# Expert blocks of a mixture layer: the order of VectorE's weight copies, the cut of its weight parts, and late norms and low parts moved to GpSimd

### Which function is being tuned?

```python
x = x + _L0_xattn_ref(_layernorm(x), ctx_1024)
x = x + _L0_ffn_ref(_layernorm(x), L0_ffn_w12, L0_ffn_w3, L0_ffn_gate_w)
...
def _L0_ffn_ref(x, w12, w3, gate_w):          # D = 256, H = 512, E = 8, top 2
    scores = jnp.einsum('btd,ed->bte', x, gate_w)
    topk_scores, topk_idx = jax.lax.top_k(scores, TOP_K)
    ...
    h12 = jnp.einsum('btd,ehd->bteh', x, w12)
    h1, h2 = (h12[..., :H], h12[..., H:])
    hidden = jax.nn.silu(h1) * h2
    expert_out = jnp.einsum('bteh,edh->bted', hidden, w3)
    return jnp.sum(total_probs[..., None] * expert_out, axis=-2)
```

### Which lines change?

VectorE's copy of weights `hold(j + 3)` goes ahead of `hidden(j + 1)` in the loop. The low parts of an expert's weights go in five pieces, the 3072 columns placed as 768 per block over four blocks; for experts 0 and 1 part of them stands before the loop. ScalarE's high part of w12 is cut in two halves for experts 2 to 7 and comes earlier, and its z and high part of a late tile stand between silu and the rounding of the hidden rows. GpSimd makes the norms of the late tiles (before, 17 instructions on VectorE; now 22) and the low parts of their z (before on VectorE). The waits' counts follow.

```diff
-        high_step = {28: (0, 0), 29: (0, 1), 30: (1, 0)}
-        low_step = {29: (0, 0), 30: (0, 1), 31: (0, 2)}
-        high_at = {4 * k - 5 + kind: (k, kind) for k in range(2, E) for kind in range(2)}
-        low_at = {4 * k - 4 + n: (k, n) for k in range(1, E) for n in range(3)}
+        LOWS = ((0, 0, 768), (0, 768, 1536), (0, 1536, 2048), (1, 0, 256), (1, 256, 1024))
+        NLOW = len(LOWS)
+        HIGHS = ((0, 0, 1024), (0, 1024, 2048), (1, 0, 1024))
+        high_step = {28: (0, 0), 29: (0, 1), 31: (1, 0)}
+        low_step = {29: ((0, 0),), 30: ((0, 1),), 31: ((0, 2), (0, 3))}
+        high_at = {4 * k - 7 + n: (k, n) for k in range(2, E) for n in range(3)}
+        low_at = {0: ((1, 2),), 1: ((1, 3), (1, 4))}
+        for k in range(2, E):
+            low_at.update({4 * k - 6: ((k, 0),), 4 * k - 5: ((k, 1),), 4 * k - 4: ((k, 2), (k, 3)), 4 * k - 3: ((k, 4),)})
...
@@ gpsimd
-            for t in range(T):
+            def late_norms():
+
+                b = len(batches) - 1
+                lo, hi = spans[b]
+                pool.wait_ge(norms_made, NORM * b)
+                pool.wait_ge(x1_stat, batches[b][3])
+                ch = Chain(pool, norms_made, NORM * b)
+                m, gap, vr, r, u = (a[:, lo:hi] for a in (msum, mdif, var, rst, tmp))
+                for _ in variance(pool, ch, stt[:, lo:hi, :], m, gap, vr, 1.0, LN_EPS):
+                    pass
+                for _ in rsqrt_small(pool, ch, r, vr, u, gap):
+                    pass
+                ch.post(pool.tensor_scalar(m, m, -1.0, None, ALU.mult))
+                ch.link(pool.tensor_tensor(nsc[:, lo:hi], r, unit[:, lo:hi], ALU.mult))
+                ch.post(pool.tensor_tensor(nbi[:, lo:hi], m, nsc[:, lo:hi], ALU.mult))
+                assert ch.n == LATE_NORM, ch.n
+
+            def low_late_z(t):
+
+                pool.wait_ge(zl_made, t)
+                pool.wait_ge(zh_made, t + 1)
+                pool.tensor_tensor(zp[:, t % ZP, D // 2:D].bitcast(F16), z[:, t % 2, :], zp[:, t % ZP, 0:D // 2].bitcast(F16), ALU.subtract)\
+                    .then_inc(zl_made, 1)
+
+            for t in range(SOON):
+                scatter(t)
+            late_norms()
+            for t in range(SOON, T):
+                low_late_z(t)
                 scatter(t)
...
@@ scalar
-            high_w(1, 1)
...
                 if j + 1 < NB:
                     silu(j + 1, 1 - u)
+                    if j in late_z:
+                        make_z(late_z[j])
+                        high_z(late_z[j])
                     round_g(j + 1, 1 - u)
                 if j:
                     keep_y(j - 1, 1 - u)
-                if j in late_z:
-                    make_z(late_z[j])
-                    high_z(late_z[j])
                 if j == EXP_AT:
                     exp_gaps(LAST)
+                if j == 0:
+                    high_w(1, 1)
                 if j in high_at:
-                    high_w(*high_at[j])
+                    high_part(*high_at[j])
...
@@ vector
-                dve.wait_ge(w_low, 3 * min(E, max(j - 1, 0) // 4 + 1))
+                dve.wait_ge(w_low, NLOW * min(E, (j - 1) // 4 + 1) if j >= 2 else 3)
...
             def rest_g(j, u):
                 after(dve, yo_made, j - 1)
                 dve.wait_ge(gh_made, j + 1)
+                if j == 0:
+                    dve.wait_ge(w_low, NLOW)
...
             hold(1, 1)
-
-            norm_links, choice_links = norms(len(batches) - 1), choose(LAST)
+            for piece in ((0, 4), (1, 0), (1, 1)):
+                low_w(*piece)
+
+            choice_links = choose(LAST)
...
                 if j < RANK_AT:
-                    advance(norm_links, 1)
                     advance(choice_links, 1)
...
-                if j + 1 < NB:
-                    hidden(j + 1, 1 - u)
-                    if j < SPREAD_AT:
-                        more(j)
-                if j in low_at:
-                    low_w(*low_at[j])
                 if j + 3 < NB:
                     hold(j + 3, 1 - u)
                     if j < SPREAD_AT:
                         more(j)
                 if j + 1 < NB:
+                    hidden(j + 1, 1 - u)
+                    if j < SPREAD_AT:
+                        more(j)
+                for piece in low_at.get(j, ()):
+                    low_w(*piece)
+                if j + 1 < NB:
                     rest_g(j + 1, 1 - u)
                     if j < SPREAD_AT:
                         more(j)
-                if j - 1 in late_z:
-                    low_z(late_z[j - 1])
```

More of the change, by code:

```diff
@@ L367, in layer0 @@
         SET_UP = 9
-        NORM = 17
+        NORM, LATE_NORM = 17, VARIANCE_N + RSQRT_N + 3
         PICK, PUT = 13, 7
@@ L441, in up_bank, with normed @@
             return PS[:, UP_BANKS[(2 * j + half) % len(UP_BANKS)], :]
+        def normed(b):
+            return NORM * (b + 1) if b < len(batches) - 1 else NORM * b + LATE_NORM
         def x_row(t):
@@ L640, in high_w, with high_part @@
             def high_w(k, kind):
-                after(act, w_low, 3 * k - (2, 0)[kind] if k else 0)
+                after(act, w_low, NLOW * k - (3, 0)[kind] if k else 0)
                 a.activation(part(kind, to[k], 0), raw(kind, own_slot[k]), ACT.Copy,
+                             scale=by_rank[:, 7 + kind, k:k + 1]).then_inc(w_high, 1)
+            def high_part(k, n):
+                kind, c0, c1 = HIGHS[n]
+                after(act, w_low, NLOW * k - (3, 0)[kind])
+                a.activation(part(kind, to[k], 0)[:, c0:c1], raw(kind, own_slot[k])[:, c0:c1], ACT.Copy,
                              scale=by_rank[:, 7 + kind, k:k + 1]).then_inc(w_high, 1)
@@ L655, in make_z @@
                 after(act, zl_made, t - 1)
-                act.wait_ge(norms_made, NORM * (batch_z[t] + 1))
+                act.wait_ge(norms_made, normed(batch_z[t]))
                 c = col_z[t]
@@ L927, in scale_gaps @@
                 dve.wait_ge(picked, PICK * (r + 1))
-                dve.wait_ge(norms_made, NORM * (b + 1))
+                dve.wait_ge(norms_made, normed(b))
                 v.tensor_tensor(dl[:, z0:z1], dl[:, z0:z1], nsc[:, c:c + z1 - z0], ALU.mult).then_inc(gap_made, 1)
@@ L1035, in low_w @@
             def low_w(k, n):
[L1036 to L1041, removed]
+                kind, c0, c1 = LOWS[n]
+                if k < 2:
+                    dve.wait_ge(w_high, 2 * k + 1 + kind)
+                else:
+                    dve.wait_ge(w_high, 4 + 3 * (k - 2) + (1 if n == 0 else 2 + kind))
+                after(dve, w_low, NLOW * k - (3, 2, 2, 0, 0)[n] if k else 0)
+                v.scalar_tensor_tensor(out=part(kind, to[k], 1)[:, c0:c1], in0=raw(kind, own_slot[k])[:, c0:c1],
+                                       scalar=by_rank[:, 7 + kind, k:k + 1], in1=part(kind, to[k], 0)[:, c0:c1],
                                        op0=ALU.mult, op1=ALU.subtract).then_inc(w_low, 1)
@@ L1367, in vector @@
                 if z1:
-                    v.memset(unit[:, col_z[z0]:col_z[z1 - 1] + 1], 0.375 * Z_SCALE).then_inc(set_up, 1)
+                    v.memset(unit[:, col_z[z0]:col_z[z1 - 1] + 1], (0.375 if z1 < T else 1.0) * Z_SCALE).then_inc(set_up, 1)
             dve.wait_ge(gm_in, 32)
@@ L1427, in vector @@
                     links()
-                    low_w(*low_step[s0])
+                    for piece in low_step[s0]:
+                        low_w(*piece)
                 for _ in range(NORM):
@@ L1464, in vector @@
                 if j == RANK_AT:
-                    advance(norm_links, NORM)
                     advance(choice_links, PICK)
```

### What did one profiled run look like?

One profiled execution on the slowest core, in us unless ns is written; L12 is line 12 of the kernel. 1 busy time (PEld: TensorE's weight loads), 2 busy tenths in 40 slices (PEclk: granted clock), 3 DMA queues, 4 the chain that ended last, 5 costly groups with the idle time before them and its releaser, 6 DMA issues.

```text
span 610.0 us, 17562 instructions
## 1 busy us (share of the span) xinstructions
PE 540.7 (89%) x5887; PEld 465.4 (76%) x5887; DVE 481.0 (79%) x1330; ACT 377.4 (62%) x689; POOL 326.2 (53%) x558
## 2 busy tenths in 40 slices
PE   5888876789988989999999999996787867999997
PEld 5777764789887879999999999995666634667665
DVE  5998878699788899766666688862786688999996
ACT  2478964344766665444444344447589769999994
POOL 2045554000015556888888443486436677888645
PEclk9866565789999999999999999999899999999999
DMA  8999851484472434999887967957953200111112
GB/s 316 386 367 418 345 168 70 140 184 131 143 154 83 143 98 84 94 99 104 100 107 101 194 106 132 125 158 172 341 197 105 71 1 1 36 45 37 44 45 79
DMA packets 88956, 87.21 MB, mean 143 GB/s; under 512 B 54179, under 2 KB 73507, under 8 KB 87846
## 3 DMA queue, kind: packets, MB, share of 16 engines
q1 hardware_dynamic: 75574, 68.26, 38.5%
q0 software_dynamic: 13296, 17.83, 17.9%
HBM read 44.35 MB, written 32.41 MB: 126 GB/s over the span
## 4 chain that ended last, share of the span: by engine, by line
PE 52%; DVE 14%; issue 8%; ACT 7%; DMA 4%; SPq 2%; POOL 1%; DVEq 0%; ACTq 0%; POOLq 0%
PE banks L814 21%; PE banks L827 10%; PE banks L2034 4%; PE banks L2010 4%; DMA z_parts<-in_ctx_rows 3%; PE banks L2013 2%; DVE hidden_T L1340 2%; PE banks L2024 2%; ACT w_slots L643 1%; PE banks L1943 1%; DVE w_slots L1040 1%; DMA rows_of_tokens<-x_rows,row_tokens 1%; PE banks L1950 1%; DVE ffn_amax L2162 1%; ACT hidden_ffn L1902 1%
## 5 line engine op out<-in xcount | busy, mean ns | idle before, releaser
L814 PE MATMUL banks<-z_turned,w_of_block 128*128 128x128 f16 x3408 | 204.9, 221 | 2.7 <-DVE w_of_block L1332 2.4
L814 PEld LDWEIGHTS banks<-z_turned,w_of_block 128*128 128x128 f16 x3408 | 199.0, 99 | 5.7 <-DVE w_of_block L1332 3.1
L601 POOL DMA_INDIRECT z_rows<-z_parts,places_in_regions x64 | 70.0, 1094 | 158.7 <-DVE z_parts L1126 74.6
L609 POOL DMA_INDIRECT rows_of_tokens<-x_rows,row_tokens x71 | 121.3, 1709 | 55.4 <-ACT x_rows L691 29.0
L681 ACT ACTIVATE hidden_T_high<-hidden_T 128x512 f16<-128x512 f32 x71 | 44.8, 631 | 132.4 <-PE banks L827 79.8
L827 PE MATMUL banks<-w_slots,hidden_T_high 128*128 x568 | 99.4, 273 | 11.8 <-DVE w_of_block L1332 11.3
L1340 DVE SCALAR_TENSOR_TENSOR hidden_T<-banks,blk_scales,silu_T 128x512 f32<-128x512 f32 x71 | 53.2, 749 | 56.7 <-PE banks L814 43.1
L1332 DVE COPY w_of_block<-w_slots 128x4096 f16 x71 | 86.9, 1223 | 2.0 <-issue 0.8
L827 PE MATMUL banks<-w_slots,hidden_T_low 128*128 x284 | 77.4, 273 | 0.0
L827 PEld LDWEIGHTS banks<-w_slots,hidden_T_high 128*128 128x128 f16 x568 | 52.6, 98 | 20.9 <-issue 16.1
L674 ACT ACTIVATE silu_T<-banks,blk_scales 128x512 f32<-128x512 f32 x71 | 48.4, 682 | 19.3 <-PE banks L814 18.8
(11 more groups left out here) (304 smaller groups left out, 1059.0 us busy)
## 6 DMA issues: line engine op xcount, KB each, us to landing
w_of_block<-in_ctx_and_x_turned SPq DMA_DIRECT2D x16, 512.0 KB, 6.6
w_slots<-in_w SPq DMA_DIRECT2D x8, 1024.0 KB, 10.5
x_rows<-in_x SPq DMA_DIRECT2D x8, 512.0 KB, 8.4
w_slots<-in_w SPq DMA_DIRECT2D x8, 512.0 KB, 11.5
rows_of_tokens<-x_rows SPq DMA_DIRECT2D x8, 512.0 KB, 3.6
rows_of_tokens<-zero_rows SPq DMA_DIRECT2D x8, 512.0 KB, 4.5
x_rows<-rows_of_tokens SPq DMA_DIRECT2D x8, 512.0 KB, 5.5
z_parts<-in_ctx_rows SPq DMA_DIRECT2D x16, 256.0 KB, 3.5
```

Source lines behind the costliest of these rows:

```text
L601: pool.indirect_dma_start(z_rows[:, :], bass.IndirectOffsetOnAxis(ap=put_at[:, t, k:k + 1], axis=0), zp[:, t % ZP, :], None).then_inc(scat ...
L609: pool.indirect_dma_start(token_rows[:, :], bass.IndirectOffsetOnAxis(ap=dest[:, j:j + 1], axis=0), X1[:, kept_at(j), :], None, compute_op ...
L814: mm = pe.matmul(up_bank(j, half)[:, hc * P:(hc + 1) * P], win[:, u, wp, c, at:at + P], zturn[:, j % ZB, k, :], start=(n == 0), stop=(n == ...
```

### What were the times without the change?

| | before |
|---|---|
| median of 3 runs | 615.26 us |
| the profiled execution, its own time | 611.75 us |
| span of the profiled execution | 610.0 us |
| TensorE (PE) busy | 540.7 us, 89% |
| VectorE (DVE) busy | 481.0 us, 79% |
| ScalarE (ACT) busy | 377.4 us, 62% |
| GpSimd (POOL) busy | 326.2 us, 53% |
| copies of a block's weights (L1332) | 71, 1223 ns each, 109.6 to 402.1 us |
| products up (L814) and down (L827) | 3408 and 852 |

### Did it help?

The kernel needs nearly the same time, 0.49% less.

| | before | changed |
|---|---|---|
| median | 614.91 us (20 runs) | 611.34 us (20 runs, 609.42 to 616.19) |
| ratio | | 0.9951, 95% interval 0.9932 to 0.997 |
| the profiled execution, its own time | 611.75 us | 612.03 us |
| its span | 610.0 us | 610.2 us |

Timed again in the experiments the changed kernel took 610.94 us against 614.71 (ratio 0.9938, 0.9914 to 0.9962). So it is 3 to 4 us faster where 7 were forecast. The profiled execution of before happens to be one of its shortest and that of the changed kernel is not, so their ends do not show the difference; stretches within them do.

The account below looks back on a forecast made before the run. VectorE feeding TensorE was taken to bound the experts' blocks until about 236 us, saturated TensorE behind. Gains of 0.9, 1 to 1.5 and 5 us, together 9.5, less 2.5 of ScalarE stall, net 7: 608.3 us, between 603 and 613.

Parts of the forecast that it names:

- VectorE's feeding of TensorE: Experts' blocks, 109 to about 236 us: VectorE feeding TensorE binds; down products wait for the weights' copy 11.3 us in 11 waits.
- TensorE is saturated behind them: Behind 236 us TensorE was taken as saturated, with a block taking 3.93 us.
- The gross gain of 9.5 us: Sum of gains claimed: 0.9 us at the start, 1 to 1.5 at block 3, 5 in blocks 4 to 27; together 9.5.
- The 0.9 us at the start: Before the first copy of a block's weights: 768 columns fewer of low parts, saving 0.9 us.
- TensorE's granted clock between 124 and 128 us: Block 3: copy starting about 120.6 instead of 122.88 us saves 2; the clock fall (0.58) costs less; 1 to 1.5 us.
- relieving VectorE: Late tiles: VectorE loses 4 us of low parts and 1.5 to 2 of norms, so wants 3.9 us a block, even with TensorE.
- the copy ahead of hidden_T: In each block VectorE's copy of weights goes first, needing only the bank that hidden_T needs; block 3's copy begins 2 us sooner.
- 4 us of low parts: Late tiles: VectorE is rid of one L1032 of 0.34 us start to start per tile, 12 tiles, 4 us.
- ScalarE stalls once, near block 14, for 2.5 us: First scatter is held until 179 us, so ScalarE stalls near block 14; 2.5 us of the gain given back.
- 0.7 us of subtraction: GpSimd's low part of a late tile, between the tiles' scatters: estimated 0.7 us, twice VectorE's; ScalarE's z two tiles on waits.
- The way to slower: Late tiles: GpSimd's 4.6 us tile paces eleven blocks through ScalarE's z, with mutual stretching; about 618 us; chance of slower 0.09.
- later stages shift whole: Stages behind the experts' early blocks move earlier by the full amount gained, leaving net 7 us.

### Why was the prediction partly right: the direction held, the gain was half?

The forecast was 7 us, from 9.5 us gained and 2.5 given back; measured were 3.6 (614.91 to 611.34 us, ratio 0.9951). **The main cause of the measured outcome: even pieces of the weights' low parts and ScalarE's z behind silu gain about 10.6 us together, and the late tiles' low parts on GpSimd take some 6.5 us of it back. Each stands behind the scatters of the tile before and so holds ScalarE, and VectorE, rid of 5.0 us of low parts, gets no relief, since its other instructions beside them take 5.9 us longer.** Two pairs of kernels that differ in the low parts alone show the cost: 612.48 and 606.05 us on one chip, 6.4 us; and with nine finished blocks handed out early, ratios of 0.9938 and 0.9822 to the kernel before, 7.1 us.

*That VectorE's feeding of TensorE bounds the first 28 blocks, and that TensorE is saturated behind them:* right. TensorE's waits for the copy of weights fell from 11.3 to 4.8 us, and blocks 27 to 55 took 110 to 111 us in both kernels.

*The gross gain of 9.5 us:* right in size, but by luck, since it was summed from other causes than those that brought it (next paragraph). With the late norms and low parts back on VectorE and all else as changed the kernel took 605.47 us against 614.71 (ratio 0.9823), and 606.05 against 613.47 (0.9869) when repeated: 9.2 and 7.4 us. Its blocks 1 to 55 took 217.5 us against 228.8. The 0.9 us at the start were not seen (block 0 at 115.31 and 116.68 us against 115.49; over all traces it began between 114.6 and 117.1), and blocks 0 to 1 lost 0.9 and 1.4 us. TensorE's granted clock between 124 and 128 us, 0.58 of full speed before, did become whole.

*That the gain comes from relieving VectorE and from the copy ahead of hidden_T:* wrong for the most part, and the first step that failed. The forecast took 4 us of low parts off VectorE's load and let its other instructions take as long as before. In blocks 13 to 27 the same 110 instructions of VectorE, the low parts of z left aside, took 67.3 us in sum with these on GpSimd and 61.4 with them on VectorE, alike in two pairs of traces: 5.9 us more for 5.0 us taken off. Where VectorE had its 6 us of norms and low parts back, the kernel was faster. With the copy at its old place as well it took 604.16 us, ratio 0.9827, the same. What carries the gain is the cut of the weights' parts (alone on the kernel before: 609.25 us, ratio 0.9915) and ScalarE's z behind silu (alone: 612.35 us, ratio 0.9949). Together they give 0.9827, which is 10.6 us of 615. The copy's place showed beside GpSimd's low parts alone (2.4 us). The late norms did relieve VectorE, and gained a microsecond in blocks 1 to 13 (48.3 us against 49.4).

*That ScalarE stalls once, near block 14, for 2.5 us:* this is the step that failed in size. The waiting was foreseen, its size was not. The reckoning let GpSimd's two scatters (2.5 to 4.3 us) and 0.7 us of subtraction keep pace with a block of 4 us once the first tile was through. Measured, the subtraction took 0.68 us, as estimated, but from low part to low part a tile took 4.93 us: single scatters ran up to 3.19 us, and 0.77 us of issue came behind each low part. ScalarE, whose z shares two buffers with it, so waited in five blocks (6.9 us, up to 3.38), ahead of the rounding that the down products need. Blocks 13 to 27 took 64.2 and 64.8 us; with the low parts on VectorE 58.3 to 59.2. The term is 5 to 6.5 us in these traces, not 2.5, VectorE's missing relief included; with 6 the forecast's own sum gives 3.5 us. An edit of the order alone shows that the place in the queue is most of it: with GpSimd's low part one tile ahead of the scatters ScalarE never waited, a tile took 4.34 us, blocks 13 to 27 took 60.8, and the kernel 607.63 us (ratio 0.9869). The 1.6 to 2.5 us that are left there fit VectorE's longer instructions, which this order kept; no run separates the two.

*The way to slower, GpSimd's tile at 4.6 us setting the pace of eleven blocks while VectorE and GpSimd stretch one another:* most of this came about, and did not make the kernel slower, because the other parts had gained more than it cost. A tile took 4.93 us, though ScalarE waited in five blocks and not in eleven. The stretching went both ways: three of VectorE's copies beside low parts took 1.58 to 2.12 us where 1.22 is usual, and scatters that met a copy took longer (median 1.68 us against 1.07). Late norms and low parts on GpSimd alone, put into the kernel before, did make it slower: 616.64 us, ratio 1.0038 (1.0014 to 1.0061). That trace shows no wait of ScalarE for GpSimd; in blocks 13 to 27 VectorE's instructions, low parts of z left aside, took 5.8 us longer there than before, for 5.0 us taken off.

*That later stages shift whole:* only up to a bound that the forecast did not name. TensorE waits for the rows of block 56, whose loads wait for GpSimd to have handed out block 47; its hand-outs begin at 234 us, behind the last late tile. The changed kernel loses 3.8 and 1.2 us behind block 55 in its two traces. With its blocks held back by GpSimd's low parts, taking that wait away was worth nothing that the timed runs resolve (610.24 against 610.94 us with nine blocks handed out early). With the low parts on VectorE the blocks get further ahead, blocks 55 to 70 took 64.3 and 63.1 us against 60.0, and early hand-outs gave 5.8 us in the medians (609.38 to 603.6 us), 3.5 of them seen in blocks 55 to 70 (63.1 to 59.5). One bound hid the other.

The Trainium skill (GPSIMD Engine Reference, section 4.1, Engine selection) advises VectorE for elementwise work on a tile and puts GpSimd at about twice as slow for two inputs. The trace gives 1.6 times for the operation by itself (0.68 us against 0.42 us on VectorE for the same 128x256); the cost came from its place in GpSimd's queue and from what it did to VectorE's instructions beside it.

What stays open: how much of the 6.5 us is VectorE's missing relief and how much ScalarE's waiting, beyond the 4 us that the order gave; and why late norms and low parts on GpSimd alone made the kernel before slower and not merely level with it.

### What carries over to other kernels?

Before work is moved from a busy engine to an idle one, see whether the two slow one another: add up what the busy engine's other instructions take before and after, since here 5.0 us taken off came back as 5.9. Then read the queue that it joins: what stands ahead of it in order, how long that takes per item with its longest cases, and which engine waits for the result and in front of what. If it must stand there, put it ahead of the long operations, which was worth 3 to 5 us of 611 here. And undo each part of a change by itself before crediting one: less work for VectorE and the copy first looked like the point and brought next to nothing, while even pieces and work placed where an engine waits anyway brought all, until the next bound (here GpSimd's hand-outs) showed.

### What did the runs show of the hardware?

GpSimd's operations and VectorE's stretch one another. The timeline of the late norms in the changed kernel, GpSimd's lines (each works on 128x12) and VectorE's of the same time:

```profile
111.53 1.05 POOL L140 TENSOR_TENSOR mean_sums<-moments_in 128x12 f32<-128x12 f32 x1 [6.00 <-DVE moments_in L978]
112.55 0.97 POOL L141 TENSOR_TENSOR mean_gaps<-moments_in 128x12 f32<-128x12 f32 x1
113.48 0.96 POOL L142 TENSOR_TENSOR vars<-moments_in 128x12 f32<-128x12 f32 x1
114.53 0.88 POOL L144 TENSOR_SCALAR mean_sums<-mean_sums 128x12 f32<-128x12 f32 x1
115.38 0.20 POOL L145 TENSOR_TENSOR mean_gaps<-mean_gaps 128x12 f32<-128x12 f32 x1
115.66 0.21 POOL L146 TENSOR_SCALAR vars<-vars 128x12 f32<-128x12 f32 x1
115.95 1.32 POOL L148 TENSOR_SCALAR mean_gaps<-mean_gaps 128x12 f32<-128x12 f32 x1
```

```profile
111.29 1.21 DVE L1380 COPY w_of_block<-w_slots 128x4096 f16 x1
112.42 2.87 DVE L1088 SCALAR_TENSOR_TENSOR w_slots<-w_slots,facts_by_rank  x3
115.31 0.75 DVE L1388 SCALAR_TENSOR_TENSOR hidden_T<-banks,blk_scales,silu_T 128x512 f32<-128x512 f32 x1
115.98 1.24 DVE L1380 COPY w_of_block<-w_slots 128x4096 f16 x1
```

Beside the copy and the low parts of weights, which read and write SBUF, an operation takes 0.88 to 1.32 us; beside hidden_T, which reads a bank of PSUM, 0.20. The first and the last of them end 0.08 and 0.05 us behind a copy of VectorE's. The Trainium skill (GPSIMD Engine Reference, section 1, Specifications) says that GpSimd's interfaces to SBUF are shared with VectorE, with contention where VectorE runs in a two-port mode or has two inputs in SBUF; the trace agrees. It shows the other direction too. VectorE's 71 copies take 1247 ns on average against 1223 before, but three of them met a low part of GpSimd's and took 1.58, 1.61 and 2.12 us. The longest of them:

```profile
177.15 2.12 DVE L1380 COPY w_of_block<-w_slots 128x4096 f16 x1
177.49 0.68 POOL L642 TENSOR_TENSOR z_parts<-work,z_parts 128x256 f16<-128x256 f32 x1
```

Scatters stretch beside the copy. Of the late tiles' 24 in the changed kernel 13 overlap a copy and take 1.68 us in the median, the longest 3.19; 11 do not and take 1.07. In the kernel before it is 1.48 us for 10 and 0.96 for 14. Of the 13, twelve end either 0.11 to 0.13 us or 0.85 to 0.92 us behind the copy's end, as if what is left of them began only there. That explains most long scatters, not all: single ones without a copy took up to 1.68 us.
